# Order of the first loads on SyncE's queue, with the opening of four engines re-ordered, in a fused diffusion, subject, expert and pooling kernel

## Chip, cores and metric

One core of one Trainium2 chip. The metric is the device time of one execution in microseconds. The program is one launch; the host only lays out the inputs (transposes, concatenations and constant tables).

## What is computed

The input `x` has 32 batches of 32 rows of 128 features. Four residual steps follow each other:

```python
x = x + du_dt(x, zX, zY, zR)              # zX*second difference along features + zY*along rows + zR*x*(1-x)
x = x + einsum('bnh,boh->bno', x, W[subject]) + bias[subject]          # W: 8 x 128 x 128
h = relu(x @ wi.T + 2*(x @ ca_i.T) @ cb_i.T + 2*(x @ A[e].T) @ B[e].T)  # 512 hidden
x = x + h @ wo.T + 2*(h @ ca_o.T) @ cb_o.T + 2*(h @ A2[e].T) @ B2[e].T   # e = subject, rank 16
p = softmax(where(mask(type), tanh(x @ W1 + b1) @ v, -1e30))            # over the 32 rows
x = x + (p @ x) / count(mask)
```

`W[subject]` is picked for each batch by an index that is known only at run time. `ca_i, cb_i, ca_o, cb_o` are the common low-rank corrections.

## The kernel before, in words

Features lie on the 128 partitions, tokens (batch times row) in the free dimension. The 1024 tokens are worked in three parts, `PARTS = [(0, 2), (2, 2), (4, 4)]`: 256, 256 and 512 tokens, that is batches 0 to 7, 8 to 15 and 16 to 31. Every engine has one program, written out by hand, and they meet only at semaphores; there is no planner. Names used below: PE is the matrix engine (TensorE), DVE is VectorE, ACT is ScalarE, POOL is GpSimd, SP is SyncE.

**Loads.** ScalarE issues `first` (the scalars and the indices). SyncE issues all others on one queue in this order (lines 228 to 238): `x_t` (part 0 of x), `second` (the second-difference matrix), `common` (the corrections and the bias table, 88 KB, into 16 of the 128 rows of `com`, which are zeroed first: the wait for `com_zeroed` stands ahead of it), `w_subject` (all eight subject matrices, 512 KB, into `wsub`), `x_next` (part 1 of x and the identity), `w_in`, `b_in`, `late` (part 2 of x), `w_out`, `pool_in`.

**Diffusion step.** PE forms the second difference of a part (`second_difference`, line 765), VectorE the neighbours along the rows and the sums (`inner_neighbours` to `add_x1`, lines 455 to 491), GpSimd the reaction term (`grow_by_rate`, `subtract_growth`, lines 246 to 254). The result is `x1`.

**Subject step.** The subject's 128 x 128 block is copied out of `wsub` for each batch into `wb` (`gather`): by ScalarE for most batches (line 331), by GpSimd for batches 5, 6, 7, 13, 14 and 15 (`HELPED`, line 256). The place in `wsub` comes from a register, read with `load_words` (line 209) from `words`, which VectorE has packed with eight indices to a word. PE multiplies (`subject_rows`, line 782), ScalarE copies the rows out of PSUM (`copy_rows`), PE turns them back (`turn_rows`). A one-hot product with the bias table (line 1007) gives `bias`, which ScalarE copies out (line 401) and which is added to `x1` as `x1b` (`add_bias`, on VectorE for part 0 and on GpSimd for the others). `high_x2` (line 513) adds `x1b` and the product, and rounds to the high half `x2h`; `add_x2` keeps the full sum `x2`; `split_x2` forms the low half `x2l`.

**Weights.** The common corrections are multiplied out once. `PS_WI` collects `twice @ wi_b` (line 1011; `twice` is two times `wi_a`, made by ScalarE) and then `w_in`'s base through the identity (`add_base`, line 776). `PS_WO` collects `common_out(0..3)` (line 770). ScalarE and VectorE split `PS_WI` into `wih` and `wil` (`split_wi`).

**Expert step and after.** All large products run as three passes, high by high, low by high and high by low. PE's order for the start is lines 1000 to 1036: warm-up products, second difference of part 0, bias product, the four `twice` products, two `common_out`, second difference of part 1, subject rows of part 0, base weights with `turn_rows(0)` between, the other two `common_out`, `high_products(0)`, subject rows of part 1, `down(0)`, `turn_rows(1)`, and so on with the other passes. From `down(0)` on, the change leaves PE's program as it is.

A wait on an engine holds everything behind it on that engine, as each engine works through its program in order.

Of the kernel before, what the change touches and what calls it, by code (L numbers as in the profile page):

```python
# [29 lines left out]
def columns(**widths):  # L30
# [24 lines left out]
    "near_ready", "along_ready", "second_done", "across_ready", "grow_ready", "rest_ready", "react_ready", "sums_ready",  # L55
    "x1_ready", "x1b_ready",
    "twice_ready", "bias_done", "bias_ready", "wb_ready", "wb_helped", "y_done", "rows_done", "rows_ready", "expert_ready",
# [11 lines left out]
def program(nc, first, x_t, second, x_next, late, w_subject, common, w_in, b_in, w_out, pool_in, out):  # L69
    with ExitStack() as ctx:  # L70
# [155 lines left out]
        @block.sync  # L226
        def _(sp):
            sp.dma_start(x[0], by_batch(x_t)).then_inc(s["d_x0"], 16)
            sp.dma_start(second_sb[:], second).then_inc(s["d_second"], 16)
            sp.wait_ge(s["com_zeroed"], 5)  # L230
            sp.dma_start(com[0:P:P // COMMON_ROWS], common).then_inc(s["d_common"], 16)
            sp.dma_start(wsub[:], w_subject).then_inc(s["d_wsub"], 16)
            sp.dma_start(x1_sb[:], x_next).then_inc(s["d_x1"], 16)
            sp.dma_start(win[:], w_in).then_inc(s["d_win"], 16)
            sp.dma_start(bin_[:], b_in).then_inc(s["d_bin"], 16)
            sp.dma_start(late_sb[:], by_batch(late)).then_inc(s["d_late"], 16)
            sp.dma_start(wout[:], w_out).then_inc(s["d_wout"], 16)
            sp.dma_start(pin[:], pool_in).then_inc(s["d_pool"], 16)

            store(sp, 0, 4)  # L240
            store(sp, 4, STEP_2)
            sp.wait_ge(s["d_out"], 16 * 3)
# [87 lines left out]
        def _(act):  # L330
# [65 lines left out]
            act.activation(warmed[:], warm[:], ACT.Tanh)  # L396
            word = dict(enumerate(load_words(act, 0, 2)))
            act.wait_ge(s["d_common"], 16)
            act.activation(twice[:], com[:, COMMON["wi_a"]], ACT.Copy, scale=ALPHA).then_inc(s["twice_ready"], 1)
            act.wait_ge(s["bias_done"], 1)  # L400
            act.copy(bias[:], PS_BIAS[:, 0:B]).then_inc(s["bias_ready"], 1)
            act.wait_ge(s["d_wsub"], 16)
            gather(0, 8)
            word |= dict(enumerate(load_words(act, 2, 4), 2))
            copy_rows(0)
            gather(8, 11)
            split_wi(0)
            split_wi(1)
            gather(11, 16)
            copy_rows(1)  # L410
            act.wait_ge(s["d_bin"], 16)
            act.copy(b1h[:], bin_[:]).then_inc(s["b1h_ready"], 1)
            split_low(0)
            act.wait_ge(s["d_wout"], 16)
# [39 lines left out]
        def _(dve):  # L454
# [52 lines left out]
            def add_bias(i):  # L507
                bs = batches(i)
                dve.wait_ge(s["bias_ready"], 1)
                dve.wait_ge(s["x1_ready"], i + 1)  # L510
                dve.tensor_tensor(x1b[:, bs], x1[:, bs], over_batch(bias[:, bs]), ALU.add).then_inc(s["x1b_ready"], 1)

            def high_x2(i):

                dve.wait_ge(s["y_done"], i + 1)
                dve.wait_ge(s["x1b_ready"], i + 1)
                dve.tensor_tensor(by_batch(x2h[:, tokens(i)]), by_batch(PS_Y[i][:, 0:P * PARTS[i][1]]),
                                  x1b[:, batches(i)], ALU.add).then_inc(s["x2h_ready"], 1)
# [6 lines left out]
            def add_last_x2(h):  # L525
# [3 lines left out]
                if not h:  # L529
                    dve.wait_ge(s["y_done"], 3)  # L530
                    dve.wait_ge(s["x1b_ready"], 3)
                dve.tensor_tensor(by_batch(x2[:, ts]), by_batch(PS_Y[2][:, w * h:w * (h + 1)]), x1b[:, bs], ALU.add)\
# [116 lines left out]
            with nc.allow_low_precision(reason="multiples of D below 2 ** 24 of it are exact in float32"):  # L649
# [10 lines left out]
                              ALU.mult).then_inc(s["expert_ready"], 1)  # L660
            add_bias(0)
            dve.wait_ge(s["d_x1"], 16)
# [3 lines left out]
            scale_second(1)  # L666
            add_up(1)
            high_x2(0)
            react_to(1)
            add_x1(1)  # L670
            add_x2(0)
# [70 lines left out]
        def _(pe):  # L742
# [242 lines left out]
            def pooled(n, i0, i1):  # L985
# [22 lines left out]
                .then_inc(s["bias_done"], 1)  # L1008
            pe.wait_ge(s["twice_ready"], 1)
            for cols in by_group(K):  # L1010
                pe.matmul(PS_WI[:, cols], twice[:], com[:, COMMON["wi_b"]][:, cols], start=not cols.start, stop=False)  # L1011
            pe.wait_ge(s["across_ready"], 1)
            common_out(0)
            common_out(1)
            pe.wait_ge(s["d_x1"], 16)
            second_difference(1)
            pe.wait_ge(s["x1_ready"], 1)
            subject_rows(0, 0, 1)
            pe.wait_ge(s["d_win"], 16)
            add_base(0, 1, 2)  # L1020
            turn_rows(0)
            add_base(3).then_inc(s["wi_done"], 1)
            common_out(2)
            common_out(3).then_inc(s["wo_done"], 1)
            high_products(0)
            pe.wait_ge(s["across_ready"], 2)
            pe.wait_ge(s["x1_ready"], 2)
            subject_rows(1, 0, 1)
            down(0)
            turn_rows(1)  # L1030
# [150 lines left out]
```

## Time and profile before

| what | us |
|---|---|
| median of 3 runs | 50.69 |
| lowest, highest of the runs | 50.46, 52.41 |
| the profiled execution, its own time | 50.56 |
| span of the profiled execution, first to last instruction | 48.7 |

The profile is of one execution. Times in it are microseconds from the start of its span, which lies 1.86 us (50.56 less 48.7) inside the execution's own time. Of the span PE is busy 43.8 us, VectorE 33.0, ScalarE 23.5 and GpSimd 18.5. The granted clock of PE is given as a share of its full 2.4 GHz; 0.50 is 1.2 GHz. A product of two 32-bit operands shows as two matrix instructions in the profile, so four products stand as x8.

### The profile page before, as it was taken

To read this page: it belongs to the slowest core of one execution; us is meant where nothing else is said; L and a number is where in the kernel's file an instruction comes from. 1 tells how busy PE (TensorE), PEld (TensorE's weight loads), DVE (VectorE), ACT (ScalarE), POOL (GpSimd) and SP (SyncE) were. 2 spreads that over 40 slices of the span, in tenths; PEclk is the share of its full clock that TensorE was granted. 3 is DMA by queue.
4 is the path that set the end of the run, shared out by engine and by line. 5 is a ranking of instruction groups with operands and counts; after the bars stand their busy time and mean duration, and the time that the engine had idled before them with its cause. 6 is when DMAs were issued, how large, how long until landed. Compare 5 with 4: busy or idle time off the path is not lost.

```text
span 48.7 us, 1194 instructions
## 1 busy us (share of the span) xinstructions
PE 43.8 (90%) x388; PEld 37.3 (76%) x388; DVE 33.0 (68%) x89; ACT 23.5 (48%) x76; POOL 18.5 (38%) x37
## 2 busy tenths in 40 slices
PE   3997499999999999999999999999999999989600
PEld 3996397977999988786785787688899989959400
DVE  2339999399669599999829999392954460666610
ACT  0910363783469979980406422475592011556600
POOL 5219359935980900801999940000003300050000
PEclk9999999999999999999999999999999999999996
DMA  0396999941000000000000000000000000000091
GB/s 0 99 226 210 366 356 379 409 150 28 0 0 0 0 0 0 0 0 0 7 7 0 0 0 0 0 13 0 0 0 0 0 0 0 0 0 13 0 363 67
DMA packets 1910, 3.28 MB, mean 67 GB/s; under 512 B 224, under 2 KB 1120, under 8 KB 1904
## 3 DMA queue, kind: packets, MB, share of 16 engines
q1 hardware_dynamic: 1616, 2.99, 18.2%
q10 hardware_dynamic: 288, 0.22, 1.3%
q8 instruction: 3, 0.05, 0.5%
q14 instruction: 3, 0.02, 0.1%
HBM read 2.69 MB, written 0.52 MB: 66 GB/s over the span
## 4 chain that ended last, share of the span: by engine, by line
PE 79%; DMA 5%; DVE 4%; ACTq 2%; issue 1%; ACT 1%; DVEq 1%
PE bank L746 15%; PE bank L747 14%; PE bank L754 12%; DMA x_sb<-x_t 5%; PE bank L792 4%; PE bank L996 3%; PE bank L767 3%; PE bank L812 3%; PE bank L854 2%; PE bank L1011 2%; PE bank L867 2%; PE bank L779 2%; ACTq L212 2%; PE bank L964 2%; PE bank L801 2%; PE bank L861 2%
## 5 line engine op out<-in xcount | busy, mean ns | idle before, releaser
L565 DVE SCALAR_TENSOR_TENSOR hl<-bank,hh 128x512 fp32r<-128x512 f32 x8 | 5.3, 686 | 2.2 <-ACT hh L361 2.2
L361 ACT ACTIVATE hh<-bank 128x512 fp32r<-128x512 f32 x8 | 4.8, 600 | 3.2 <-PE bank L754 3.0
L336 ACT COPY wb<-wsub 128x128 f32 x26 | 6.0, 300 | 0.5 <-DMA wsub<-w_subject 0.5
L269 POOL TENSOR_TENSOR part<-e,rden 128x128 f32<-128x128 f32 (+1 forms) x2 | 0.7, 346 | 13.6 <-DVE rden L625 13.6
L759 PE MATMUL bank<-const-float32-0.0 128*128 128x128 f32 x16 | 3.5, 397 | 0.8 <-PEq L1172 0.8
L746 PE MATMUL bank<-hh,woh 128*128 128x256 f32 (+1 forms) x12 | 4.0, 336 | 0.0
L746 PE MATMUL bank<-hh,a2h 128*128 128x256 f32 (+1 forms) x12 | 4.0, 333 | 0.0
L759 PEld LDWEIGHTS bank<-const-float32-0.0 128*128 128x128 f32 x16 | 3.3, 308 | 0.7 <-issue 0.7
L754 PE MATMUL bank<-hl,woh 128*128 128x256 f32 (+1 forms) x12 | 3.8, 320 | 0.0
L747 PE MATMUL bank<-hh,wol 128*128 128x256 f32 (+1 forms) x12 | 3.8, 319 | 0.0
L747 PE MATMUL bank<-hh,a2l 128*128 128x256 f32 (+1 forms) x12 | 3.8, 318 | 0.0
L253 POOL TENSOR_TENSOR rest<-centre,grow 128x256 f32<-128x256 f32 (+1 forms) x3 | 2.6, 878 | 2.4 <-DVE along L468 2.3
L746 PE MATMUL bank<-lowh,b1h 128*128 128x512 f32 x8 | 3.3, 414 | 0.0
L341 ACT COPY y<-bank 128x256 f32<-128x256 f32 (+1 forms) x3 | 1.3, 445 | 3.9 <-PE bank L792 3.9
L754 PE MATMUL bank<-lowl,b1h 128*128 128x512 f32 x8 | 3.1, 391 | 0.0
L747 PE MATMUL bank<-lowh,b1l 128*128 128x512 f32 x8 | 3.1, 390 | 0.0
L263 POOL TENSOR_TENSOR x1b<-x,bias 128x256 f32<-128x256 f32 (+1 forms) x2 | 1.7, 832 | 3.3 <-DVE x L505 2.4
L366 ACT ACTIVATE attn<-bank,pin 128x64 f32<-128x64 f32 (+1 forms) x3 | 1.0, 330 | 3.7 <-PE bank L964 3.7
L357 ACT CAST lowh<-low 128x256 fp32r<-128x256 f32 (+1 forms) x3 | 1.4, 477 | 2.7 <-DVE low L549 2.7
L754 PE MATMUL bank<-hl,a2h 128*128 128x256 f32 (+1 forms) x9 | 2.7, 295 | 0.0
L382 ACT ACTIVATE e<-masked,below 128x32 f32<-128x32 f32 x6 | 1.9, 313 | 1.6 <-DVE below L601 1.6
L754 PEld LDWEIGHTS bank<-hl,woh 128*128 128x128 f32 x12 | 2.3, 188 | 0.2
(144 smaller groups left out, 123.6 us busy)
## 6 DMA issues: line engine op xcount, KB each, us to landing
wout<-w_out SPq DMA_DIRECT2D x1, 576.0 KB, 6.7
wsub<-w_subject SPq DMA_DIRECT2D x1, 512.0 KB, 4.1
win<-w_in SPq DMA_DIRECT2D x1, 320.0 KB, 4.3
bin_<-b_in SPq DMA_DIRECT2D x1, 256.0 KB, 5.6
late_sb<-late SPq DMA_DIRECT2D x1, 256.0 KB, 5.8
out<-res SPq DMA_DIRECT2D x1, 256.0 KB, 2.0
x_sb<-x_next SPq DMA_DIRECT2D x1, 192.0 KB, 4.0
pin<-pool_in SPq DMA_DIRECT2D x1, 146.0 KB, 6.6
```

The lines of the kernel that those rows point to most:

```text
L253: pool.tensor_tensor(rest[:, bs], over_batch(centre[:, bs]), grow[:, bs], ALU.subtract)\
L263: pool.tensor_tensor(x1b[:, bs], x1[:, bs], over_batch(bias[:, bs]), ALU.add).then_inc(s["x1b_ready"], 1)
L336: act.copy(wb[:, b], wsub[:, bass.ds(at, D)]).then_inc(s["wb_ready"], 1)
L361: act.activation(hh[:, c, k], PS_HID[K * c + k][:], ACT.Relu).then_inc(s["hh_ready"], 1)
L382: act.activation(e[:, g], masked[:, g], ACT.Exp, bias=below[:, g:g + 1], accum_out=esum[:, g:g + 1]).then_inc(s["e_ready"], 1)
L565: dve.scalar_tensor_tensor(out=hl[:, c, k], in0=PS_HID[K * c + k][:], scalar=0.0, in1=f32(hh[:, c, k]), op0=ALU.max, op1=ALU.subtract).the ...
L746: pe.matmul(o, wh, vh, start=start, stop=False)
L747: pe.matmul(o, wl, vh, start=False, stop=False)
L754: return [pe.matmul(o, wh, vl, start=False, stop=stop) for o, wh, wl, vh, vl, start, stop in which]
L759: pe.matmul(PS_WARM[where][:, 0:P], zeros, zeros, start=True, stop=True)
L767: last = pe.matmul(PS_DIFF[i][:, cols], second_sb[:], x[i][:, Q * g:Q * (g + 1)], start=True, stop=True)
L792: last = pe.matmul(PS_ROWS[i][S * q:S * (q + 1), D * g:D * (g + 1)], x1[:, b], wb[:, b], start=True, stop=True)
```

## The change

SyncE issues `w_subject` ahead of the `com_zeroed` wait and of `common`, on the same queue. ScalarE waits for `w_subject` first and copies the blocks of batches 0 to 7 before it makes `twice` and copies the bias; it copies those of batches 8 to 15 in one piece ahead of `split_wi`, and reads the second pair of index words behind `b1h`. VectorE finishes `x1` of part 1 before it adds the bias to part 0 and forms `x2h` of part 0; the wait for the bias moves in front of `add_x1(1)`, and the semaphore for part 0 is split off as `x1b_first`. PE takes all four `common_out` products directly behind the bias product, the `twice` products behind the subject rows of part 0, the base weights in pairs around `turn_rows(0)`, and the subject rows of part 1 ahead of `high_products(0)`. No instruction is added or removed, but for the waits.

```diff
--- before.py
+++ after.py
@@ -53,7 +53,7 @@
     "d_first", "d_x0", "d_second", "d_x1", "d_wsub", "d_common", "d_win", "d_bin", "d_late", "d_wout", "d_pool", "d_out",
     "warm_ready", "com_zeroed", "prod_ready", "words_ready", "hot_ready", "centre_ready",
     "near_ready", "along_ready", "second_done", "across_ready", "grow_ready", "rest_ready", "react_ready", "sums_ready",
-    "x1_ready", "x1b_ready",
+    "x1_ready", "x1b_first", "x1b_ready",
     "twice_ready", "bias_done", "bias_ready", "wb_ready", "wb_helped", "y_done", "rows_done", "rows_ready", "expert_ready",
     "x2_ready", "x2h_ready", "x2l_ready", "low_done", "low_ready", "lowh_ready", "lowl_ready",
     "wi_done", "wi_ready", "wih_ready", "wil_ready", "b1h_ready", "b1l_ready", "a2h_ready", "a2l_ready",
@@ -227,9 +227,9 @@
         def _(sp):
             sp.dma_start(x[0], by_batch(x_t)).then_inc(s["d_x0"], 16)
             sp.dma_start(second_sb[:], second).then_inc(s["d_second"], 16)
+            sp.dma_start(wsub[:], w_subject).then_inc(s["d_wsub"], 16)
             sp.wait_ge(s["com_zeroed"], 5)
             sp.dma_start(com[0:P:P // COMMON_ROWS], common).then_inc(s["d_common"], 16)
-            sp.dma_start(wsub[:], w_subject).then_inc(s["d_wsub"], 16)
             sp.dma_start(x1_sb[:], x_next).then_inc(s["d_x1"], 16)
             sp.dma_start(win[:], w_in).then_inc(s["d_win"], 16)
             sp.dma_start(bin_[:], b_in).then_inc(s["d_bin"], 16)
@@ -395,21 +395,20 @@
             act.wait_ge(s["warm_ready"], 1)
             act.activation(warmed[:], warm[:], ACT.Tanh)
             word = dict(enumerate(load_words(act, 0, 2)))
+            act.wait_ge(s["d_wsub"], 16)
+            gather(0, 8)
             act.wait_ge(s["d_common"], 16)
             act.activation(twice[:], com[:, COMMON["wi_a"]], ACT.Copy, scale=ALPHA).then_inc(s["twice_ready"], 1)
             act.wait_ge(s["bias_done"], 1)
             act.copy(bias[:], PS_BIAS[:, 0:B]).then_inc(s["bias_ready"], 1)
-            act.wait_ge(s["d_wsub"], 16)
-            gather(0, 8)
-            word |= dict(enumerate(load_words(act, 2, 4), 2))
             copy_rows(0)
-            gather(8, 11)
+            gather(8, 16)
             split_wi(0)
             split_wi(1)
-            gather(11, 16)
             copy_rows(1)
             act.wait_ge(s["d_bin"], 16)
             act.copy(b1h[:], bin_[:]).then_inc(s["b1h_ready"], 1)
+            word |= dict(enumerate(load_words(act, 2, 4), 2))
             split_low(0)
             act.wait_ge(s["d_wout"], 16)
             act.copy(a2h[:], wout[:, W_OUT["a"]]).then_inc(s["a2h_ready"], 1)
@@ -506,14 +505,13 @@
 
             def add_bias(i):
                 bs = batches(i)
-                dve.wait_ge(s["bias_ready"], 1)
                 dve.wait_ge(s["x1_ready"], i + 1)
-                dve.tensor_tensor(x1b[:, bs], x1[:, bs], over_batch(bias[:, bs]), ALU.add).then_inc(s["x1b_ready"], 1)
+                dve.tensor_tensor(x1b[:, bs], x1[:, bs], over_batch(bias[:, bs]), ALU.add).then_inc(s["x1b_first"], 1)
 
             def high_x2(i):
 
                 dve.wait_ge(s["y_done"], i + 1)
-                dve.wait_ge(s["x1b_ready"], i + 1)
+                dve.wait_ge(s["x1b_ready" if i else "x1b_first"], 1)
                 dve.tensor_tensor(by_batch(x2h[:, tokens(i)]), by_batch(PS_Y[i][:, 0:P * PARTS[i][1]]),
                                   x1b[:, batches(i)], ALU.add).then_inc(s["x2h_ready"], 1)
 
@@ -528,7 +526,7 @@
                 ts, bs = slice(T + w * h, T + w * (h + 1)), slice(BU * (2 + h), BU * (3 + h))
                 if not h:
                     dve.wait_ge(s["y_done"], 3)
-                    dve.wait_ge(s["x1b_ready"], 3)
+                    dve.wait_ge(s["x1b_ready"], 2)
                 dve.tensor_tensor(by_batch(x2[:, ts]), by_batch(PS_Y[2][:, w * h:w * (h + 1)]), x1b[:, bs], ALU.add)\
                     .then_inc(s["x2_ready"], 1)
 
@@ -658,16 +656,17 @@
             add_x1(0)
             dve.tensor_scalar(expert[:], subjects, first_sb[:, FIRST["expert"]], ALPHA, ALU.is_equal,
                               ALU.mult).then_inc(s["expert_ready"], 1)
-            add_bias(0)
             dve.wait_ge(s["d_x1"], 16)
             inner_neighbours(1)
             outer_neighbours(1)
             scale_neighbours(1)
             scale_second(1)
             add_up(1)
+            react_to(1)
+            dve.wait_ge(s["bias_ready"], 1)
+            add_x1(1)
+            add_bias(0)
             high_x2(0)
-            react_to(1)
-            add_x1(1)
             add_x2(0)
             split_wi(0)
             split_x2(0)
@@ -1006,26 +1005,26 @@
             pe.wait_ge(s["hot_ready"], 1)
             pe.matmul(PS_BIAS[:, 0:B], com[:, COMMON["bias"]], hot[:], start=True, stop=True)\
                 .then_inc(s["bias_done"], 1)
-            pe.wait_ge(s["twice_ready"], 1)
-            for cols in by_group(K):
-                pe.matmul(PS_WI[:, cols], twice[:], com[:, COMMON["wi_b"]][:, cols], start=not cols.start, stop=False)
             pe.wait_ge(s["across_ready"], 1)
             common_out(0)
             common_out(1)
+            common_out(2)
+            common_out(3).then_inc(s["wo_done"], 1)
             pe.wait_ge(s["d_x1"], 16)
             second_difference(1)
             pe.wait_ge(s["x1_ready"], 1)
             subject_rows(0, 0, 1)
+            pe.wait_ge(s["twice_ready"], 1)
+            for cols in by_group(K):
+                pe.matmul(PS_WI[:, cols], twice[:], com[:, COMMON["wi_b"]][:, cols], start=not cols.start, stop=False)
             pe.wait_ge(s["d_win"], 16)
-            add_base(0, 1, 2)
+            add_base(0, 1)
             turn_rows(0)
-            add_base(3).then_inc(s["wi_done"], 1)
-            common_out(2)
-            common_out(3).then_inc(s["wo_done"], 1)
-            high_products(0)
+            add_base(2, 3).then_inc(s["wi_done"], 1)
             pe.wait_ge(s["across_ready"], 2)
             pe.wait_ge(s["x1_ready"], 2)
             subject_rows(1, 0, 1)
+            high_products(0)
             down(0)
             turn_rows(1)
             rest_products(0)
```

## Rows read from the trace of the kernel before

**Rows 1.** Windows: length, busy us of each engine (instructions), PE clock, DMA share, GB/s

```profile
6.00:46.00 40.00, 39.58 (x366) 33.31 (x366) 29.23 (x77) 21.68 (x73) 15.72 (x26) 1.00 0.12 42
```

**Rows 2.** Waits of PE: for whom, us in total, times, longest

```profile
PE bank L1007 <- DMA com<-common: 0.6, 1, 0.6
PE bank L1011 <- ACT twice L399: 0.3, 1, 0.3
```

**Rows 3.** SyncE's DMA issues (start, length); then KB and us from issue to landing

```profile
1.63 0.55 SPq L231 DMA_DIRECT2D com<-common  x1
2.23 0.57 SPq L232 DMA_DIRECT2D wsub<-w_subject  x1
...
wsub<-w_subject SPq DMA_DIRECT2D x1, 512.0 KB, 4.1
x_sb<-x_next SPq DMA_DIRECT2D x1, 192.0 KB, 4.0
com<-common SPq DMA_DIRECT2D x1, 88.0 KB, 3.6
```

**Rows 4.** Windows, columns as in rows 1

```profile
3.00:4.40 1.40, 1.40 (x12) 1.40 (x10) 1.15 (x5) 0.00 (x0) 0.94 (x2) 1.00 0.88 149
4.40:6.40 2.00, 1.00 (x7) 0.70 (x7) 1.93 (x7) 0.38 (x2) 0.90 (x2) 1.00 0.98 365
47.40:47.90 0.50, 0.00 (x0) 0.00 (x0) 0.00 (x0) 0.00 (x0) 0.00 (x0) 1.00 0.72 250
47.90:48.30 0.40, 0.00 (x0) 0.00 (x0) 0.00 (x0) 0.00 (x0) 0.00 (x0) 0.57 0.00 0
```

**Rows 5.** Chain that ended last, in order of time: start, us, what

```profile
6.01 1.16 PE bank L1011 x8
7.16 0.45 PE bank L773 x4
7.61 0.45 PE bank L767 x4
8.06 0.57 PE bank L792 x16
8.63 0.86 PE bank L779 x6
9.50 0.22 PE bank L801 x2
...
10.49 0.71 PE bank L854 x4
11.20 0.57 PE bank L792 x16
11.77 0.64 PE bank L812 x4
...
13.65 0.61 PE bank L812 x4
```

**Rows 6.** Timeline of PE: start, us, instruction, times, idle before it

```profile
4.21 0.39 PE L759 MATMUL bank<-const-float32-0.0 128*128 128x128 f32 x2
5.25 0.41 PE L1007 MATMUL bank<-hot,com 128*128 128x32 f32 x2 [0.65 <-DMA com<-common]
```

**Rows 7.** Timeline of ScalarE; then its sequencer's register work: ns min/median/max, first and last start

```profile
6.51 1.19 ACT L336 COPY wb<-wsub 128x128 f32 x5 [0.49 <-DMA wsub<-w_subject]
9.97 0.65 ACT L353 CAST wih<-bank 128x256 fp32r<-128x256 f32 x2 [0.31 <-PE bank L779]
13.86 0.41 ACT L357 CAST lowh<-low 128x256 fp32r<-128x256 f32 x1 [1.13 <-DVE low L549]
...
L212 ACTq FUSED_REGOPS  x4: 152/154/172, 5.1 to 8.2; - x4
L212 ACTq TENSOR_LOAD <-words x2: 507/600/692, 4.4 to 7.4; - x2
```

**Rows 8.** Timeline of GpSimd

```profile
8.60 0.85 POOL L253 TENSOR_TENSOR rest<-centre,grow 128x256 f32<-128x256 f32 x1
```

## The prediction

> **What bounds the kernel now.** I read the windows table first. From 6.0 to 46.0 us the matrix engine (PE) is busy for 39.58 of 40 us [rows 1]: it is the bound, with no stage of another kind between. So only two things can move the end: the moment at which its unbroken work begins, and the products, pauses and stalls inside it. Then I read who makes PE wait. Apart from the program's start there are two waits in the whole run: 0.6 us for the DMA of `common` (the corrections and the bias table) and 0.3 us for ScalarE's `twice` [rows 2]. The reader sees in these two views that every load that lands before PE asks for it is worth nothing earlier, and that `common` is the one that PE really waits for. The change puts 512 KB in front of exactly that load.
>
> **When the corrections land.** Before, SyncE issues `common` at 1.63 us and it lands 3.6 us later, at 5.23; `w_subject` is issued at 2.23 and lands 4.1 later, at 6.33 [rows 3]. After, the two trade places: `w_subject` is issued at about 1.6 and `common` at about 2.2. The `com_zeroed` wait that stands ahead of `common` is met before 1.63, so moving it costs and gives nothing; the whole issue slots (0.55 and 0.57) only swap, and `x_next` behind them is issued at the same time. Is the queue short of work between them? From 3.0 to 4.4 the DMA engines are 0.88 busy but move only 149 GB/s; from 4.4 to 6.4 they are 0.98 busy at 365 GB/s [rows 4]. So no gap, only a slow first stretch, and 88 + 512 KB must pass either way. With the bytes kept and the order turned, the last of the two lands when the last did before: `common` at 6.33. A second reading gives the late end: `common` keeps its own latency and is pushed back by the 512 KB (524 kB at 365 GB/s is 1.44 us), 5.23 + 1.44 = 6.67. The early end: were the slow stretch a property of `common` (its 1.4 us at 149 GB/s moves 209 kB, which takes 0.57 at 365), the pair would finish 0.83 earlier, at 5.5. I take 6.33, as it needs no assumption beyond the busy share. `w_subject` then lands by about 6.33 - 90/365 = 6.1.
>
> The Trainium skill, page "DMA: Bandwidth & Descriptors", section Specifications, puts the ceiling of the path into SBUF at 435 GB/s. Estimated from that page alone, 524 kB push `common` back by 1.2 us, to 6.43, and the sum below would come to +0.29 in place of +0.19; the trace's 365 GB/s is under that ceiling.
>
> **PE's work up to one point common to both orders.** I take the end of `down(0)`, because both programs have issued the same products by then, from the bias product on. Before it ends at 11.77 + 0.64 = 12.41 [rows 5]. After that point the two PE programs are identical. The pieces are read from the chain, where a piece includes the pause before a new kind of product:
>
> - bias product: 2 instructions starting at 5.25, 0.41 us in all [rows 6]; a result takes some 0.2 to come out behind the last start, in which the next product can enter. Taken 0.20.
> - `common_out(0..3)`: two of them take 0.45 [rows 5], so 0.90.
> - `second_difference(1)`: 0.45. `subject_rows(0)`: 0.57.
> - the four `twice` products: 1.16 where they open the stretch, 0.90 at the pace of the others (2 x 0.45), with a pause of 0.2 because they now follow the 32-column products, as `add_base` shows after them (0.86 for six where 0.66 is the pace). Taken 1.12.
> - `add_base` in two pairs, 0.45 each, with `turn_rows(0)` of 0.22 between: 1.12.
> - `subject_rows(1)` 0.57, `high_products(0)` 0.71 with its pause, `down(0)` 0.61 as the second one has it behind the same kind of product.
>
> Sum: 0.20 + 0.90 + 0.45 + 0.57 + 1.12 + 1.12 + 0.57 + 0.71 + 0.61 = 6.25. The start is 6.35 (landing plus the 0.02 seen before the bias product), so `down(0)` ends at 12.60 against 12.41: **0.19 us later**. In other words `common` may land at 6.14 for nothing to change: from 5.25 to 12.41 the old order takes 7.16 us, the new one 6.25. The 0.91 are the wait for `twice` and what stands around it (5.25 to 6.01 holds only 0.20 of bias product, 0.56), the pause ahead of `add_base` (0.2), a stall before `high_products(0)` (9.50 + 0.22 + 0.22 + 0.45 = 10.39, but it begins at 10.49, 0.1) and roundings. The later start spends 1.1.
>
> **What must not become the bound meanwhile.** The edits on the other engines I cost at nothing; each has PE as its cover:
>
> - ScalarE: `gather(0, 8)` needs `w_subject` (6.1) and begins some 0.2 behind it; five copies take 1.19 [rows 7], so they are done at 7.5; PE wants the first rows at 6.35 + 0.2 + 0.9 + 0.45 = 7.9. Cover 0.4 us. `twice` and the bias copy come behind the gather, at about 7.8 and 8.0; PE wants `twice` at 8.5.
> - The copies for batches 8 to 15 now run ahead of `split_wi`. PE finishes `add_base` at 10.7 and needs both `wih` halves for `high_products(0)` after `subject_rows(1)` at 11.3 plus a pause; the two casts take 0.65 together [rows 7], so the second half is ready at about 11.45, when PE is in the first half. Cost 0 to 0.1.
> - `load_words(2, 4)` moves behind `b1h`: one register load of 0.5 to 0.7 and two register operations of 0.15 [rows 7], 1.0 us. It would be done by 13.5; ScalarE sat idle for 1.13 before `split_low(0)` at 13.86 [rows 7]. Without that cover it would cost PE up to 0.6.
> - GpSimd: its gather starts some 0.2 earlier and `rest` of the second part comes at about 8.4 to 9.2 (before 8.60 to 9.45 [rows 8]).
> - VectorE: `react_to(1)` and `add_x1(1)` now come before `add_bias(0)` and `high_x2(0)`. `react` at 9.3, `x1` at 9.7, `x1b` at 10.1, `x2h(0)` at 10.4, each 0.34 behind the other, ready at 10.85; PE wants it at 11.3. PE wants `x1` of part 1 at 10.7. The removed `bias_ready` wait in `add_bias` reappears before `add_x1(1)`; the bias is copied by 8.0, so it never waits. What stands behind it on VectorE (everything up to `wil` and `x2l(0)`) is thus held only by the react chain.
> - `x_next` lands 4.0 after its issue near 2.8 [rows 3], at 6.8; PE asks for it at 7.45.
>
> **The sum.** The profiled execution has 50.56 us, 48.7 of them span. 50.56 + 0.19 = 50.75. The median of the runs shown is 50.69, 0.13 above it, which gives 50.88. I say **50.8**. A measurement of this kernel tells about 2%, 1.0 us, from no change.
>
> **Rivals.**
>
> 1. The corrections land early. The slow first stretch [rows 4] belongs to `common`'s 16 long rows and is passed cheaply when it stands behind a full stream: landing 5.5 to 5.8, PE opens 0.3 to 0.6 us before the break-even of 6.14: 50.56 - 0.4 = 50.2, 50.3 by the median. For it: the rate really is 149 GB/s just when `common` moves. Against: `w_subject`'s own packets are in that stretch too, as the engines stay 0.88 busy. Chance 0.17.
> 2. The granted clock falls in PE's opening gap; this is the one on the slower side. PE stops at 4.6 [rows 6] and would stand still to 6.35, 1.75 us; before, the bias product broke this gap at 5.25 and the clock stayed at 1.00, the 2.4 GHz level. The end of the run shows what idleness does: PE works until shortly before 46.0 [rows 1], the clock is still 1.00 at 47.4 to 47.9 and 0.57 in the next window, so it went to the 1.2 GHz level some 2 us after PE stopped [rows 4]. The new gap is 0.2 to 0.3 us short of that. Its place is the first products after 6.35: `common_out`, the second difference and `subject_rows(0)`, 1.92 us at full clock, would take up to twice that. It decides from the point where the corrections land at about 6.6. Price up to 1.9 us: 52.6. Chance 0.12. The Trainium skill, page "TensorE: Matmul & The Clock Gate", section What's actually happening, says likewise that the clock is passed at half rate to an engine that has been idle, and that this happens in whole windows that run free of the kernel, so that a gap of one length can fall either way.
> 3. The corrections land later still, 6.67 or beyond, without a clock change: + 0.5, 51.2. For it: `common` had 1.4 us more latency than the loads ahead of it. Chance 0.08.
> 4. A new wait: `x2h(0)` or the copies come late by more than their 0.4 us of cover, as the react chain now stands before them: + 0.3 on top, 51.1. Chance 0.05.
>
> My forecast (`common` at 6.2 to 6.5, all covers hold) has 0.58, and by itself 50.5 to 51.1. Range 50.3 to 51.7: it holds the forecast, rivals 3 and 4 and most of rival 1; left out are rival 2 (0.12) and the far part of rival 1. Faster by over 2%: 0.03, the far part of rival 1. Slower by over 2%: 0.13, rival 2 and a little of rival 3. The rest, 0.84, is within 2%.
>
> **What would show it.** In the changed profile: `common` landing at about 6.3 and PE's bias product directly behind it; PE's wait for the DMA near 1.75 us and none for `twice`; `w_subject` near 6.1; the end of `down(0)` at about 12.6; clock 1.00 from 6 to 46; no PE wait over 0.1 before `high_products(0)`. The forecast is wrong if `down(0)` ends before 12.2 or after 13.0, if a window between 6 and 13 shows a clock under 1.00, or if the stretch behind `down(0)` is longer than before although its program is the same.

## The result, and the profile after

The changed kernel takes 1.0123 times the time of the one before, 95% interval 1.0087 to 1.0158: 0.62 us more on 50.69, so 51.3. The profiled execution has 51.19 us and a span of 49.4, against 50.56 and 48.7. The ratio leaves out the executions that ran clearly longer than the others: of the changed kernel these are four of six (53.0 to 54.1 us, three of them with a mean granted clock of 0.967), so that its plain median is 53.05, and of the kernel before two of six (52.41 and 52.62).

The windows of the changed kernel (columns as in rows 1 and 4) give the same picture of the bound, with a later beginning:

```profile
3.00:4.40 1.40, 1.40 (x9) 1.40 (x8) 1.15 (x5) 0.00 (x0) 0.94 (x2) 1.00 0.84 198
4.40:6.40 2.00, 0.91 (x5) 0.68 (x4) 1.79 (x6) 0.00 (x0) 0.90 (x2) 1.00 0.95 308
6.00:46.00 40.00, 39.02 (x356) 33.23 (x360) 29.78 (x76) 21.44 (x73) 15.87 (x26) 1.00 0.12 42
```

PE is busy 39.02 of the 40 us where it was busy 39.58 [rows 1]. Its start at 6.78 alone leaves 0.78 us of the window empty; 0.2 of that come back in smaller pauses and in the later end. Its waits (for whom, us, times, longest) are down to one behind the program's start, and it is the longer one:

```profile
PE bank L1006 <- DMA com<-common: 1.5, 1, 1.5
```

The wait for `twice` [rows 2] is gone. SyncE's issues (start, length), and then the landing of the three loads (KB, us from issue):

```profile
1.63 0.42 SPq L230 DMA_DIRECT2D wsub<-w_subject  x1
2.10 0.55 SPq L232 DMA_DIRECT2D com<-common  x1
```

```profile
wsub<-w_subject SPq DMA_DIRECT2D x1, 512.0 KB, 4.7
x_sb<-x_next SPq DMA_DIRECT2D x1, 192.0 KB, 4.4
com<-common SPq DMA_DIRECT2D x1, 88.0 KB, 4.6
```

So `w_subject` lands at 1.63 + 4.7 = 6.33, the very time that it had before [rows 3], although it was issued 0.6 earlier; `common` lands at 2.10 + 4.64 = 6.74, 1.5 us later than before; `x_next` at 2.69 + 4.4 = 7.09 (it is issued at 2.69, behind both), 0.2 to 0.3 later. The chain of waits (start, us, what) from the issue of `common` to the end of `down(0)`:

```profile
2.10 4.64 DMA com<-common
...
6.78 0.41 PE bank L1006 x2
7.19 0.97 PE bank L772 x8
8.16 0.45 PE bank L766 x4
8.61 0.57 PE bank L791 x16
9.18 1.09 PE bank L1019 x8
10.27 0.45 PE bank L778 x4
10.72 0.22 PE bank L800 x2
...
11.38 0.57 PE bank L791 x16
11.96 0.69 PE bank L853 x4
12.65 0.44 PE bank L811 x4
```

`down(0)` ends at 12.65 + 0.44 = 13.09, against 12.41 [rows 5]: 0.68 later, and that is all of the 0.7 us by which the span is longer. From the bias product on the new order takes 13.09 - 6.78 = 6.31 us, the old one 7.16. Behind `down(0)` nothing is gained or lost.

The opening shows one more thing. PE's timeline of the changed kernel, and then of the one before, at the first second difference:

```profile
3.88 1.06 PE L766 MATMUL bank<-x_sb,second_sb 128*128 128x128 f32 x4
```

```profile
3.75 0.63 PE L767 MATMUL bank<-x_sb,second_sb 128*128 128x128 f32 x4
```

The same four instructions take 1.06 us in one execution and 0.63 in the other. I read the slower pace as the 1.2 GHz level of PE's clock, and the faster one as the 2.4 GHz level, though the warm-up products in front began at 0.77 in both. This is an inference from the pace: the granted-clock column says 1.00 in both. At the start of a run the pace of equal products is therefore the thing to read.

The work of the other engines that PE was forecast to cover, ScalarE first, then VectorE (start, us, instruction):

```profile
6.56 1.20 ACT L336 COPY wb<-wsub 128x128 f32 x5 [3.88 <-DMA wsub<-w_subject]
7.66 0.30 ACT L401 ACTIVATE twice<-com 128x128 f32<-128x128 f32 x1
14.47 0.41 ACT L357 CAST lowh<-low 128x256 fp32r<-128x256 f32 x1 [1.55 <-DVE low L547]
```

```profile
10.21 0.43 DVE L490 TENSOR_TENSOR x<-sums,react 128x256 f32<-128x256 f32 x1
11.07 0.43 DVE L515 TENSOR_TENSOR x2h<-bank,x1b 128x256 fp32r<-128x256 f32 x1
```

### The profile page after: what moved, and what is told of

Its sections match the earlier page's. It is cut to its first block, busy times and chain, and to the rows that moved or that the text cites. A ratio compares the mean times of both kernels' runs of the same rounds, so it can differ in the third digit from the quotient of the medians.

```text
span 49.4 us, 1194 instructions
## 1 busy us (share of the span) xinstructions
PE 44.1 (89%) x388; PEld 37.8 (77%) x388; DVE 33.8 (68%) x89; ACT 23.4 (47%) x76; POOL 18.7 (38%) x37
## 3 DMA queue, kind: packets, MB, share of 16 engines
HBM read 2.69 MB, written 0.52 MB: 65 GB/s over the span
## 4 chain that ended last, share of the span: by engine, by line
PE 78%; DMA 9%; SPq 2%; DVE 2%; issue 1%; ACT 1%; DVEq 1%
PE bank L745 15%; PE bank L746 14%; PE bank L753 12%; DMA com<-common 9%; PE bank L791 4%; PE bank L995 3%; PE bank L766 3%; PE bank L853 2%; PE bank L866 2%; PE bank L1019 2%; PE bank L811 2%; PE bank L772 2%; PE bank L963 2%; PE bank L860 2%; PE bank L948 2%; PE bank L924 2%
## 5 line engine op out<-in xcount | busy, mean ns | idle before, releaser
L258 POOL COPY wb<-wsub 128x128 f32 x6 | 1.9, 355 | 1.3 <-DMA wsub<-w_subject 1.3
```

The source lines that it names most:

```text
L258: pool.tensor_copy(wb[:, b], wsub[:, bass.ds(at, D)]).then_inc(s["wb_helped"], 1)
```

## The experiments

**1. The engines' new order alone.** The queue as before:

```diff
-            sp.dma_start(wsub[:], w_subject).then_inc(s["d_wsub"], 16)
             sp.wait_ge(s["com_zeroed"], 5)
             sp.dma_start(com[0:P:P // COMMON_ROWS], common).then_inc(s["d_common"], 16)
+            sp.dma_start(wsub[:], w_subject).then_inc(s["d_wsub"], 16)
```

> The engines' new order with SyncE's old one (common ahead of w_subject). Theory (the late landing of common is the whole loss, the new order of PE is itself a gain): common lands at 5.2 again, PE runs the bias and the four common_out products to 6.4, then meets x_next (6.8) and the copies of blocks 0 to 7 (to 7.8), so its work is no longer gap free; subject_rows(0) ends near 8.0 and down(0) at 12.1 to 12.3 (before 12.41, changed kernel 13.09). Time 50.3 to 50.6, 0.6 to 0.9 under the changed kernel. Rival (the new order costs by itself, as x2h(0) and the copies now stand behind longer chains): down(0) at 12.8 or later, time 51.0 or more, with a PE wait of 0.3 or more before high_products(0).

Measured: ratio 0.9996 (0.9957 to 1.0035), ten executions from 50.40 to 51.08. `common` landed at 4.33, `w_subject` at 6.2, `x_next` at 2.84 + 4.70 = 7.54. The chain of that profile:

```profile
2.84 4.70 DMA x_sb<-x_next
...
7.58 0.71 PE bank L766 x4
...
11.11 0.66 ACT wih L353 x2
...
12.49 0.44 PE bank L811 x4
```

PE finished the `common_out` products at 6.5 and stood for 1.1 us until `x_next` was there; later it met ScalarE's `wih` casts for 0.1. `down(0)` ended at 12.93 in this execution (12.1 to 12.3 was expected), whose 51.07 us are near the upper end of the ten. What follows: putting `common` back brings back all of the loss, so the new order of the engines costs nothing by itself. But the gain that I had expected on top (0.1 to 0.4 under the kernel before) is not there: in this profile the third load takes the place of the first as the wait. The rival's numbers (12.8 or later, 51.0 or more) fit this one execution, but not its cause: the wait ahead of `high_products(0)` is 0.1 where it asked for 0.3, and the 1.1 us are those of `x_next`.

**2. The swap alone**, every engine in its old order:

```diff
+            sp.dma_start(wsub[:], w_subject).then_inc(s["d_wsub"], 16)
             sp.wait_ge(s["com_zeroed"], 5)
             sp.dma_start(com[0:P:P // COMMON_ROWS], common).then_inc(s["d_common"], 16)
-            sp.dma_start(wsub[:], w_subject).then_inc(s["d_wsub"], 16)
```

> The two loads swapped on SyncE's queue, every engine in its old order. Theory: common at 6.7, the bias product at 6.8; twice is made as soon as common is there, so the first twice product starts near 7.15 in place of 6.01, and ScalarE's block copies wait behind twice and the bias copy, from 7.3 to 8.5. PE ends down(0) 1.1 to 1.4 later than before, 13.5 to 13.8; time 51.7 to 52.1. So the re-ordering would have given back 0.4 to 0.7 of it. Rival (the landing is what counts, the engines' order gives nothing back): down(0) at 13.1, time 51.2, as the changed kernel.

Measured: 51.61 in the profiled execution (four in all, 51.61, 52.05, 54.64 and 54.77; too few agree for a ratio). Its chain:

```profile
7.14 1.09 PE bank L1011 x8
...
12.84 0.64 PE bank L812 x4
```

The first `twice` product begins at 7.14 and `down(0)` ends at 13.48. The changed kernel, with `common` landing at the same time, ends it at 13.09. So the engines' new order gives back 0.4 of 1.07, the lower edge of what the theory said. It does not hang on one landing: from the landing of `common` to the end of `down(0)` pass 6.79 us here and 6.79 in experiment 8, against 6.35 in the changed kernel and 6.35 in experiment 3. The rival is out.

**3. The opening gap filled.** The changed kernel with five more warm-up products:

```diff
             second_difference(0)
-            keep_warm(0, 1)
+            keep_warm(0, 6)
```

> The changed kernel with six warm-up products in place of one behind the first second difference, so that PE has something to do for 1.1 us more of its opening gap; no product of the computation moves. Theory (part of the changed kernel's executions, those with a mean granted clock of 0.967 and 53.0 to 53.5 us, lose PE's clock in the opening gap): every execution has a clock of 1.00 up to the last product and 51.1 to 51.4 us. Rival (those executions have another cause): the same share of them is there again, near 53. In either case the lowest time stays within 0.1 of 51.2, since the products end before common lands at 6.7.

Measured: twelve executions, all from 50.78 to 51.45 us; ratio 1.0082 (1.0044 to 1.0120). None near 53, where the changed kernel had four of six from 53.0 to 54.1. The changed kernel was not run again beside this one; experiment 2, which was, had two of four near 54.7. The same edit on experiment 2 follows below. `common` landed at 6.80 in its profile and `down(0)` ended at 13.15.

**4. `common` on ScalarE's queue**, behind `first`:

```diff
             act.dma_start(first_sb[:], first).then_inc(s["d_first"], 16)
+            act.wait_ge(s["com_zeroed"], 5)
+            act.dma_start(com[0:P:P // COMMON_ROWS], common).then_inc(s["d_common"], 16)
...
             sp.dma_start(wsub[:], w_subject).then_inc(s["d_wsub"], 16)
-            sp.wait_ge(s["com_zeroed"], 5)
-            sp.dma_start(com[0:P:P // COMMON_ROWS], common).then_inc(s["d_common"], 16)
```

> The changed kernel with common issued on ScalarE's queue at about 1.2 us (behind first) and w_subject on SyncE's at 1.6. Theory (common is late only because 512 KB stand ahead of it in its own queue): common lands at 4.5 to 5.5, w_subject at 6.0 to 6.5, x_next near 6.9. PE's opening is then held by x_next: second_difference(1) from 6.9, down(0) at 12.1 to 12.4, time 50.3 to 50.6. Rival (the DMA engines are busy up to 6.4 whatever the queue, so common shares them with w_subject and lands late anyway): common at 6.0 or later, down(0) at 12.5 to 12.8, time 50.8 to 51.0.

Measured: ratio 1.0077 (1.0033 to 1.0122) from six of twelve executions; all twelve lie from 50.81 to 52.73, and the six longest, 51.99 and more, are not in the ratio. So it is no better than the changed kernel as far as these intervals tell. Landings (KB, us from issue; the issues were at 1.64, 2.10 and 1.62):

```profile
wsub<-w_subject SPq DMA_DIRECT2D x1, 512.0 KB, 5.2
x_sb<-x_next SPq DMA_DIRECT2D x1, 192.0 KB, 5.3
com<-common ACTq DMA_DIRECT2D x1, 88.0 KB, 4.1
```

`common` at 5.72, a full 1.0 earlier than in the changed kernel, but `w_subject` at 6.8 and `x_next` at 7.4. Neither theory had it whole: the other queue does get `common` past the 512 KB, but in this profile the two large loads land later, by 0.5 and 0.3 us, than in the changed kernel's. That they pay for it fits, and is not shown by one profile each: in the other kernels with `w_subject` first it landed from 6.0 to 6.5. The profiled execution (52.29 us) is one of the six long ones, and shows where its time went. PE's timeline, and the window row for one us of it:

```profile
6.21 2.06 PE L772 MATMUL bank<-com 128*128 128x128 f32 x8
8.06 1.06 PE L766 MATMUL bank<-x_sb,second_sb 128*128 128x128 f32 x4
```

```profile
6.40:7.40 1.00, 1.00 (x6) 1.00 (x6) 0.41 (x2) 0.41 (x2) 0.30 (x2) 1.00 1.04 377
```

The eight `common_out` instructions take 2.06 us where the changed kernel's take 1.14, and the second difference 1.06 where it takes 0.61: by their pace the products were at the 1.2 GHz level until about 10.1, though PE is busy for the whole of that window and the column says 1.00. Before it, PE had worked at the lower pace to 5.4 and stood for 0.4. `down(0)` ends at 13.72 + 0.44 = 14.16 although `common` landed 1.0 earlier.

**5. Half of `w_subject` ahead of `common`**, half behind it, four warm-up products in the gap:

```diff
-            sp.dma_start(wsub[:], w_subject).then_inc(s["d_wsub"], 16)
+            sp.dma_start(wsub[:, 0:E * D // 2], w_subject[:, 0:E * D // 2]).then_inc(s["d_wsub"], 16)
             sp.wait_ge(s["com_zeroed"], 5)
             sp.dma_start(com[0:P:P // COMMON_ROWS], common).then_inc(s["d_common"], 16)
+            sp.dma_start(wsub[:, E * D // 2:], w_subject[:, E * D // 2:]).then_inc(s["d_wsub2"], 16)
```

> The changed kernel with only the first half of w_subject (256 KB) ahead of common and the other half behind it, and four warm-up products in the opening gap. Theory (each KB in front of common moves the end, at the rate of the stream): common lands 262 kB / 365 GB/s = 0.7 us earlier than with all of it ahead (6.80 in e3_gap_filled), at 6.1, and down(0) ends 0.6 to 0.7 earlier, at 12.5; time 50.5 to 50.7. Rival (the landing is set by a slow engine or by the latency of the 16 long rows, not by the bytes ahead): common at 6.5 or later and time 50.9 or more.

Measured: four executions from 51.57 to 52.16. `common` landed at 5.5, 1.3 us earlier than in experiment 3 and 0.9 earlier than the earliest of the kernels with all of `w_subject` ahead (6.44, experiment 7); the bytes taken away from its front explain 0.7. The time did not follow, because PE now waited for another load:

```profile
PE bank L769 <- DMA x_sb<-x_next: 1.5, 1, 1.5
```

`x_next`, issued at 3.31, landed at 8.65. The run does not test how the time follows the landing of `common`, as it moved two landings at once. What it does show is the pattern of experiment 1 again, harder. The kernel before, run beside experiments 5 to 8, had five of seven executions from 52.1 to 52.6 us, so these four experiments have no ratio, and their profiles carry the reading.

**6. PE's old order** in the changed kernel, gap filled as in 3. The edit puts back, behind the bias product, the removed lines of the diff's last hunk (the `twice` products first, two `common_out`, later the other two, `high_products(0)` ahead of `subject_rows(1)`).

> The changed kernel with PE's old order and the gap filled; ScalarE, VectorE and the queue as changed. Theory (PE's new order is what takes the wait for twice out, since ScalarE now makes twice behind the block copies, at 7.7 to 8.0): PE stands from 7.05 to 8.0 behind the bias product, down(0) ends at 14.2 to 14.4 (13.15 in e3_gap_filled), time 52.2 to 52.5. Rival (PE's order is neutral, as the same products are to be done by the same point): down(0) at 13.2 to 13.4 and time within 0.2 of e3_gap_filled, 51.0 to 51.4.

Measured: four executions from 52.97 to 53.16, 0.5 and more over the expectation. PE's waits:

```profile
PE bank L1010 <- ACT twice L401: 0.8, 1, 0.8
PE bank L853 <- DVE x2h L515: 0.4, 1, 0.4
```

The wait for `twice` is there with 0.8, and another that I had not counted: the second difference of part 1 comes later in this order, `x1` of part 1 with it, and `x2h(0)`, which in VectorE's new order stands behind that, keeps `high_products(0)` for 0.4. `down(0)` ends at 14.85. The rival is out: once `twice` is made behind the block copies, PE's new order is needed.

**7. VectorE's old order** in the changed kernel, gap filled as in 3:

```diff
+            dve.wait_ge(s["bias_ready"], 1)
+            add_bias(0)
             dve.wait_ge(s["d_x1"], 16)
...
             add_up(1)
+            high_x2(0)
             react_to(1)
-            dve.wait_ge(s["bias_ready"], 1)
             add_x1(1)
-            add_bias(0)
-            high_x2(0)
             add_x2(0)
```

> The changed kernel with VectorE's old order (bias added to part 0 before x_next is worked, high_x2(0) ahead of react_to(1)) and the gap filled. Theory (with the bias as late as 8.0 the old order would hold the whole of part 1 behind it): inner_neighbours(1) from 8.4, high_x2(0) near 11.1 and x1 of part 1 at 12.2 in place of 10.6, so that PE waits 0.7 to 0.9 before subject_rows(1); time 51.9 to 52.2. Rival (VectorE has slack enough): within 0.2 of e3_gap_filled.

Measured: four executions from 51.82 to 52.28. PE's part of the chain, and then VectorE's timeline:

```profile
10.64 0.45 PE bank L778 x4
11.08 0.91 issue
11.99 0.64 PE bank L791 x16
```

```profile
7.75 0.43 DVE L509 TENSOR_TENSOR x1b<-x,bias 128x256 f32<-128x256 f32 x1 [1.07 <-ACT bias L403]
10.67 0.43 DVE L515 TENSOR_TENSOR x2h<-bank,x1b 128x256 fp32r<-128x256 f32 x1 [0.31 <-PE bank L800]
11.02 0.41 DVE L484 SCALAR_TENSOR_TENSOR react<-rest,x_sb 128x256 f32<-128x256 f32 x1
11.46 0.42 DVE L490 TENSOR_TENSOR x<-sums,react 128x256 f32<-128x256 f32 x1
```

PE stands 0.91 us ahead of `subject_rows(1)` at 11.08, just until `x1` of part 1, 11.46 + 0.42, is there. The chain calls it "issue", as the wait for the copies in front of it had long been met; VectorE's row beside it names the cause. As the theory said.

This run also shows what experiment 5 could not, how much a later landing costs. Up to 11.08 its PE program is that of the changed kernel. In it, in the changed kernel and in experiment 3 `common` landed at 6.44, 6.74 and 6.80, and the piece behind `add_base` begins at 11.08, 11.38 and 11.44. Each tenth of a microsecond in the landing is a tenth at that point.

**8. The swap alone with the gap filled**: experiment 2 with the edit of experiment 3.

> The two loads swapped alone, every engine in its old order, as e2_swap_only but with the opening gap filled with six warm-up products in place of one. Theory: all executions keep the upper clock and lie at 51.5 to 51.8, so the engines' new order gives back 0.4 (down(0) was at 13.48 against 13.09). Rival (the executions near 54.7 have a cause other than PE's opening gap): some lie above 53 again.

Measured: four executions from 51.63 to 51.94. The two of four near 54.7 in experiment 2 have no counterpart, which with four executions of each is weak by itself. The times are at the upper edge of the forecast and over it, as `common` landed at 6.95 here; `down(0)` ended at 13.10 + 0.64 = 13.74.

**9. The loads in the order of PE's use.** `common`, `x_next`, `w_subject`, and the engines fitted to it:

```diff
             sp.dma_start(com[0:P:P // COMMON_ROWS], common).then_inc(s["d_common"], 16)
+            sp.dma_start(x1_sb[:], x_next).then_inc(s["d_x1"], 16)
+            sp.dma_start(wsub[:], w_subject).then_inc(s["d_wsub"], 16)
...
-            pool.wait_ge(s["d_wsub"], 16)
-            gather(*helped[:3])
             pool.wait_ge(s["d_x1"], 16)
             grow_by_rate(1)
             subtract_growth(1)
+            pool.wait_ge(s["d_wsub"], 16)
+            gather(*helped[:3])
             gather(*helped[3:])
```

ScalarE makes `twice` and the bias copy ahead of the blocks again, and PE takes the `twice` products ahead of `subject_rows(0)`; the rest is as changed.

> Common first, then x_next, then w_subject; ScalarE makes twice and the bias copy ahead of the block copies, GpSimd works part 1 of x ahead of its copies, PE has the twice products ahead of the subject rows; the rest as changed. Theory (PE's opening is held by whichever of common, x_next and the blocks lands after PE asks for it, so they should land in the order of PE's use): common 4.3 to 5.2, x_next near 5.9, w_subject near 6.8; PE runs from 5.25 on with at most 0.3 of pauses until the last blocks are copied (8.2), down(0) ends at 11.7 to 12.0, time 49.9 to 50.3. Rival (the block copies, now 0.5 later, are the next wait): PE stands 0.5 or more before subject_rows(0), time 50.5 or more.

Measured: ratio 0.9985 (0.9965 to 1.0005), twelve executions from 50.27 to 51.04. The chain:

```profile
5.25 0.41 PE bank L1006 x2
5.66 0.97 PE bank L772 x8
6.63 0.45 PE bank L766 x4
7.08 0.89 PE bank L1017 x8
7.97 1.11 PE bank L791 x16
...
11.73 0.44 PE bank L811 x4
```

The opening is free of pauses from 5.25 to 8.0, and then `subject_rows(0)` takes 1.11 us in place of 0.57: the blocks are copied only from 7.41 on, as `w_subject` lands at 2.84 + 4.4 = 7.2. `down(0)` ends at 12.17, 0.24 before the kernel of before; expected was 11.7 to 12.0. Both theories had a part: the order frees 0.78 us of PE's opening, and the block copies take 0.54 of it back. Its ratio is the lowest of all that were tried, but it can't be told from the kernel before or from experiment 1, and is 1.4% under the changed one by the two ratios (0.9985 / 1.0123).

**10. The kernel before with its gap filled** (`keep_warm(0, 3)` in place of 1).

> The kernel before with three warm-up products in place of one behind the first second difference; nothing else. Theory (its executions of 52.4 to 52.8 us, 4 of 29, are late rises of PE's clock): none above 51.5, lowest time as before, 50.4 to 50.6, as the added products end by 5.1 where the clock is up; where it is not yet, they delay the bias product by some 0.3. Rival: as many near 52.5 as before.

Measured: ratio 1.0012 (0.9987 to 1.0037), twelve executions, all from 50.51 to 50.95. The kernel before, run beside it 23 times, had three from 52.47 to 52.57; at that share, twelve without one would still come about one time in five, so this run alone decides little. In the profile the first products ran at the lower pace again (1.28 us for the six instructions of the warm-up products), so that they held the bias product, which began at 6.22 in place of 5.25; expected was a delay of some 0.3. `down(0)` ended at 12.84, 0.43 later than in the kernel before, and the 50.95 us are the longest of the twelve.

## Why the prediction came out as it did

**The bound and the wait: right.** PE's unbroken work sets the end, `common` is the wait that opens it, and the change moves that load back. Experiment 1 puts `common` back and the loss is gone; in three profiles the point behind `add_base` moves one to one with the landing.

**The landing of `common`: mis-sized, and this is the step that missed.** "With the bytes kept and the order turned, the last of the two lands when the last did before: `common` at 6.33." It landed at 6.74, and in the five other kernels with this order of the queue at 6.44 to 6.95. The term was 0.41 too small. It has two parts. `w_subject` was to land at 6.1, as the 88 KB no longer stand ahead of it, and landed at 6.33; in the kernels with it first it landed from 6.0 to 6.5, in those with `common` first (before, experiments 1 and 10) from 6.2 to 6.3, so it gains next to nothing. And `common` was to land 0.25 behind it, and landed 0.41 behind, 0.4 to 0.6 in all six. The second reading in the same paragraph, `common`'s own latency plus the 512 KB, gave 6.67 and came near. That its mechanism is right is not shown: it took 365 GB/s where the changed kernel's window has 308, and in experiment 5 half of the bytes moved `common` by more than the 0.7 us of that sum.

The windows explain less than they seem to. From 3.0 to 6.4 the DMA engines moved 198 x 1.4 + 308 x 2.0 = 893 kB, before 149 x 1.4 + 365 x 2.0 = 939 kB [rows 4]. But experiment 1, with the old order of the queue, has the changed kernel's rates:

```profile
3.00:4.40 1.40, 1.40 (x9) 1.40 (x8) 1.19 (x5) 0.00 (x0) 0.97 (x2) 1.00 0.87 199
4.40:6.40 2.00, 1.85 (x15) 1.64 (x14) 1.89 (x6) 0.03 (x1) 0.87 (x2) 1.00 0.96 306
```

So the slower second stretch does not belong to the new order; what sets these rates was not tried and stays open. Rival 1 (the slow first stretch belongs to `common`'s 16 rows, and the landing comes at 5.5 to 5.8) is out: the stretch is at 198 GB/s with `w_subject` in front too, and `common` landed at 6.74.

The estimate from the Trainium skill's "DMA: Bandwidth & Descriptors" (section Specifications, 435 GB/s), 6.43, fell short as well: the run shows 308 GB/s from 4.4 to 6.4.

**PE's work to the end of `down(0)`: right in the sum, by luck in two of its terms.** 6.25 forecast, 6.31 measured. The bias product with the four `common_out` took 0.41 + 0.97 = 1.38 where the forecast had 0.20 + 0.90 = 1.10, 0.28 too little; `down(0)` took 0.44 where it had 0.61, 0.17 too much. The others hold within 0.03: second difference 0.45, subject rows 0.57, `twice` products 1.09 (1.12), base and turn 1.11 (1.12), subject rows 0.58 (0.57), high products 0.69 (0.71).

**The covers: they all held**, though `x1` of part 1 and `x2h(0)` came 0.5 to 0.6 later than forecast. The blocks were copied by 7.76 (PE asked at 8.61), `twice` was ready at 7.96 (9.18), `x1` at 10.64 (11.38), `x2h(0)` by 11.5 (11.96), `load_words(2, 4)` cost nothing: ScalarE stood idle for 1.55 before `split_low(0)`. Experiments 6 and 7 show what PE's and VectorE's new orders are worth with the late corrections: about 1.6 us (14.85 - 13.15, less 0.1 by which `common` landed later there) and 0.9. Against the old order of all engines together the gain is only the 0.4 of experiment 2; there ScalarE makes `twice` ahead of the block copies, so neither of the two waits arises.

**The sum.** With the measured landing the working gives 6.74 + 0.04 + 6.25 = 13.03 against 12.41, +0.62; measured were +0.68 at that point and +0.62 in the time. The forecast was 50.8; 51.3 is inside the range, but above the 50.5 to 51.1 that the likeliest case gave itself. By the prediction's own sign, `down(0)` after 13.0, the likeliest case is wrong: 13.09. What happened is rival 3, a landing of 6.67 or beyond with the clock as it was (+0.5, 51.2), to which I gave 0.08. What I put down for it was misread: `common`'s latency before was 3.6 us against 2.5 and 2.4 of the two loads ahead, 1.1 to 1.2 more and not 1.4.

**The clock rival: it happens, and in more executions than its 0.12 said.** It was priced at 52.6, and the changed kernel's executions with a mean granted clock of 0.967 took 53.0 to 53.5. Filling the gap with products that compute nothing left none over 51.45 in 12 (experiment 3), none over 51.94 in 4 where two of 4 had been near 54.7 (experiments 2 and 8), and none over 50.95 in 12 for the kernel before (experiment 10). The share of long executions differs much between the sets of runs: the kernel before had 4 of 29 from 52.4 to 52.8 beside experiments 1 to 4, 5 of 7 beside 5 to 8 and 3 of 23 beside 9 and 10. But the 16 executions of experiments 5 to 8, all with the gap filled, lie within 0.6 us of the lowest of their own kernel. That the gap matters is thus shown by the runs together; how is not. Experiment 4's long execution has the products behind the gap at half pace with a mean clock of 1.00, so there PE had not come up yet when the gap came, which I had not thought of. Of the executions with 0.967 no profile was taken, so where their clock fell stays open.

The end of the run was no measure for this. Before, the clock fell some 2 us after PE stopped [rows 4]. In the changed kernel PE stops at 46.52, and the last window of its profile still has 1.00:

```profile
48.70:49.40 0.70, 0.00 (x0) 0.00 (x0) 0.00 (x0) 0.00 (x0) 0.00 (x0) 1.00 0.00 0
```

The gap itself was shorter than forecast, 1.47 us and not 1.75, since PE's first products, at the lower pace, ended at 5.3 and not at 4.6. The rule of the Trainium skill's "TensorE: Matmul & The Clock Gate" (section What's actually happening), that the gate works in windows that run free of the kernel, fits: up to the first second difference PE's program is the same in all kernels here, and it took 0.61 to 0.63 us in four profiles (before, experiments 6, 7 and 9) and 0.94 to 1.06 in the eight others.

## What to carry to other kernels

If one engine's unbroken work sets the end, order the loads of a queue by the time at which that engine asks for each, and count the bytes ahead of the first one it needs: here 512 KB in front of it cost 1.5 us of landing, of which the slack of the old order hid 0.4 and the new order of the engines another 0.4. Moving the first load up helps only until the next one is the wait, so look at the second and third landing before promising a gain. Where the engine must stand in its first microseconds, give it something to multiply, but no more than fits before the load is there: with the gap filled, the 40 executions of six kernels all lay within 0.7 us of the lowest of their own kernel. In experiment 3 it cost nothing on the path; in experiment 10 the added products, at the lower pace, held the bias product and `down(0)` came 0.43 later.

## What the runs showed that I had not expected

- A load issued 0.6 us earlier, and ahead of an 88 KB one in place of behind it, landed no earlier: `w_subject`, issued at 2.23 and at 1.63, landed at 6.33 both times.
- Bytes did not price the landings: with 256 KB taken from its front `common` landed 0.9 to 1.3 us earlier (at 5.5), and `x_next`, with the same bytes ahead of it in one more transfer, landed at 8.65 in place of 7.1. Why is open.
- In the same place and order of the queue `common` landed between 4.33 and 5.23 (before, experiments 1, 9 and 10). A forecast from one profile carries about half a us of that.
- The granted-clock column can stay at 1.00 while the products run at half pace in the first 10 us of an execution (2.06 us against 1.14 for the same eight instructions).
